# Cross-attention on eight cores: normalisation with the heads put together ahead of the reciprocal, last denominators in a bank of their own, an eviction and a split moved back in the last step

## The chip, the cores and the metric

The kernel runs on all 8 cores of one Trainium2 chip. Each core takes 4 of the 32 batch entries and does the same program on them; nothing is exchanged between cores. The metric is the device time in microseconds of the slowest core. All engine times below are from one profiled execution on its slowest core (core 2), counted from the start of that core's span.

## What is computed

Cross attention of 56 queries over 1500 context rows, 32 heads of width 16, then an output projection, a residual and a layer norm:

```
Q = (hidden_states @ Wq.T + bq)          # 32 x 56 x 512, 32 heads of 16
K = (vision_features @ Wk.T + bk)        # 32 x 1500 x 512
Vv = (vision_features @ Wv.T + bv)
scores = einsum('blhd,bvhd->bhlv', Q, K) / sqrt(16)
attn = softmax(where(mask, scores, -inf))
ctx = einsum('bhlv,bvhd->blhd', attn, Vv).reshape(B, L, H)
x = hidden_states + ctx @ Wo.T + bo
out = (x - mean(x)) / sqrt(var(x) + 1e-05) * ln_g + ln_b
```

The kernel divides by the softmax's sum after the product with V, and adds the bias `bv` there too, since the weights of a row add up to one.

## The kernel before

**Tiling.** A step `t` (0 to 15) is one batch entry and one group of 128 columns (8 heads); `g = t % 4`. A step has four units `u = 4t + j`, each two heads by 56 queries (112 columns) against 1500 keys. For a unit TensorE makes the scores twice: `score_rows(u)` (L424), with keys along the free axis, of which VectorE takes the row maximum (`row_max`, L930 to L934), and `score_keys(u, i)` (L446), with keys on partitions, in three groups i = 0, 1, 2 of four chunks of 125 keys. `turn_max(u)` (L430) turns the maximum into a row, ScalarE's `evict_max` (L737) copies it into the queries, and `exps(u, ...)` (L746) takes the exponential of each group into `p_ring`; `AB` are groups 0 and 1, `C` is group 2. Groups go alternately into two PSUM banks `ps_keys`, so a group waits for the exponential two groups back.

**Products and normalisation.** `times_v(t)` (L467) multiplies the exponentials of step t with V into bank `ps_o`: columns 0 to 55 hold the product of all rows with the first head's queries, 56 to 111 that with the second's, and rows of the wrong head are junk that masks of zeros and ones (`even_mask`, `odd_mask`) take out. `denominators(t)` (L475) adds the sums into columns 112 to 167 of the same bank and raises `pv_done`. `normalise(t)` on VectorE (L956 to L966) then makes `att`, and `att_ready` lets the next `times_v` write the bank. Sums over keys (`chunk_sum`, L942) run on VectorE; in the last step GpSimd makes most of them by trees of additions (L1169 to L1192), and VectorE the last three (`part_sum`, L950).

**Order.** The order of each engine is written out by hand, engine by engine, with semaphores between; nothing is scheduled. For steps 2 to 14 a loop runs the projections of step t, the scores of step t-1 and the products of step t-2 on TensorE. In that loop VectorE does `normalise(t-2)` between `row_max(u+3)` and `chunk_sum(u+2)`.

**The last step** (t = 15, units 60 to 63) is written out apart. V's last piece goes through `project_v(15, ...)` into bank `ps_v` and is copied out by ScalarE's `evict_v(15, 2)` (L731), which raises `v_ready` to its last value, 48. Two readers wait for 48: `times_v(14)`, ahead of its first matmul (`if g % 2 == 0: pe.wait_ge(v_ready, (t + 2) * NV)`), and `out_product(1, 0)`, which writes the bank later. `split_att_lo(2, ...)` on GpSimd (L1145) makes the low part of the attention output of group 2 for `out_product(1, 2)` (L514 to L516). At the very end TensorE runs `times_v(15, 0)`, `times_v(15, 1)`, `last_denominators_first` (waits for four sums of GpSimd and one of VectorE), `times_v(15, 2)`, `last_denominators_rest`, `add_residual` (L522), `out_product(1, 2)` and `out_product(1, 3)` (L509, waits for `att_ready` of step 15); VectorE's statistics and the last scaling follow, and the store of the second half of the rows.

Of the kernel before, what the change touches and what calls it, by code (L numbers as in the profile page):

```python
# [8 lines left out]
ALU = mybir.AluOpType  # L9
# [3 lines left out]
P = 128  # L13
B_ALL, L, S, D = 32, 56, 1500, 512
# [5 lines left out]
T = B * NG  # L20
SC = 125
# [9 lines left out]
PW = 2 * L  # L31
HW = NJ * PW
NX = B * L
NT = 2
TR = NX // NT
SH = 4
NSH = NCH // SH
# [9 lines left out]
def build_program(nc, ctxT, maskT, xT, x_rows, wqT, wkT, wvT, woT, constants, bo, ln_g, ln_b, out):  # L47
    with ExitStack() as ctx:
        def sb(name, shape, dt=F32):
            return ctx.enter_context(nc.sbuf_tensor(name + "_sb", shape, dt))  # L50
# [4 lines left out]
        def sem(name):  # L55
            return ctx.enter_context(nc.semaphore(name))
# [14 lines left out]
        m3 = sb("m3", [P, 2, 3], F32R)  # L71
        ident_r = sb("ident_r", [P, PW], F32R)
        o_rec = sb("o_rec", [P, L])
        o_odd = sb("o_odd", [P, L])
        att = sb("att", [P, NG, NX])
        ones = sb("ones", [P, 2, 32])
# [115 lines left out]
        tail_sum_ready = sem("tail_sum_ready")  # L192
        pv_done = sem("pv_done")
        rec_ready = sem("rec_ready")
        odd_ready = sem("odd_ready")
        even_ready = sem("even_ready")
        att_ready = sem("att_ready")

        wo_hi_ready = sem("wo_hi_ready")
# [53 lines left out]
        def last_sum(j, i):  # L253


            if (j, i) in ((2, 2), (3, 1)):
                return p_sum[0:SC, LAST % 2, j]
            return p_sum[0:SC, (LAST + 1) % 2, ((2, 0), (3, 0), (3, 2)).index((j, i))]


        def key_bank(n):
# [94 lines left out]
        def _(pe):  # L356
# [93 lines left out]
            def times_v(t, i=None):  # L450

                g = t % NG
                if i is None:
                    pe.wait_ge(exp_done, (t + 1) * NJ * NSH)
                else:
                    pe.wait_ge(exp_done, ((t + 1) * NJ - 1) * NSH + i + 1)
                if i is None or i == 0:
                    if t:
                        pe.wait_ge(att_ready, t)
                    if g % 2 == 0:  # L460
                        pe.wait_ge(v_ready, (t + 2) * NV)
                    elif t == LAST:
                        pe.wait_ge(v_ready, T * NV)
                for c in range(NCH) if i is None else range(i * SH, (i + 1) * SH):
                    for j in range(NJ):
                        at = g * P + 32 * j
                        nc.tensor.matmul(  # L467
                            ps_o[32 * j:32 * j + 32, 0:PW], v_sb[0:SC, c, at:at + 32],
                            p_ring[0:SC, (t * NJ + j) % NPR, c],
                            start=(c == 0), stop=(c == NCH - 1), skip_group_check=True)  # L470


            def add_sums(j, sums, first=True, last=True):
                for h in range(2):
                    mm = nc.tensor.matmul(  # L475
                        ps_o[32 * j:32 * j + 32, PW:PW + L], ones[0:SC, h], sums[:, h * L:(h + 1) * L],
                        start=(first and h == 0), stop=(last and h == 1), skip_group_check=True)
                return mm

            def denominators(t):  # L480
                pe.wait_ge(sum_ready, (t + 1) * NJ)
                for j in range(NJ):
                    mm = add_sums(j, p_sum[0:SC, t % 2, j])
                mm.then_inc(pv_done, 1)

            def last_denominators_first():
# [211 lines left out]
        def _(act):  # L698
# [181 lines left out]
            evict_v(LAST, 1)  # L880
            exps(u, AB)
            evict_max(u + 1)
            evict_v(LAST, 2)
            exps(u, C)
            exps(u + 1, AB)
            evict_max(u + 2)
            exps(u + 1, C)
            exps(u + 2, AB)
# [22 lines left out]
        def _(dve):  # L911
# [40 lines left out]

            def normalise(t):
                b, g = divmod(t, NG)
                dve.wait_ge(pv_done, t + 1)
                nc.vector.reciprocal(o_rec[:, :], ps_o[:, PW:PW + L]).then_inc(rec_ready, 1)  # L956
                dve.wait_ge(rec_ready, t + 1)
                nc.vector.scalar_tensor_tensor(
                    out=o_odd[:, :], in0=ps_o[:, L:PW], scalar=odd_mask, in1=o_rec[:, :],
                    op0=ALU.mult, op1=ALU.mult).then_inc(odd_ready, 1)  # L960
                nc.vector.scalar_tensor_tensor(
                    out=ps_o[:, 0:L], in0=ps_o[:, 0:L], scalar=even_mask, in1=o_rec[:, :],
                    op0=ALU.mult, op1=ALU.mult).then_inc(even_ready, 1)
                dve.wait_ge(odd_ready, t + 1)
                dve.wait_ge(even_ready, t + 1)
                nc.vector.scalar_tensor_tensor(  # L966
                    out=att[:, g, b * L:(b + 1) * L], in0=ps_o[:, 0:L], scalar=bv_sb[:, g:g + 1],
                    in1=o_odd[:, :], op0=ALU.add, op1=ALU.add).then_inc(att_ready, 1)

            def split_wk_lo(i):  # L970
                groups = (slice(0, 1), slice(1, NG))[i]
# [127 lines left out]
        def _(pool):  # L1099
# [61 lines left out]
            for j in range(2):  # L1161
# [5 lines left out]
                else:  # L1167
# [6 lines left out]
                pool.wait_ge(tree_step, 3 * j + 3)  # L1174
                nc.gpsimd.tensor_tensor(p_sum[0:SC, LAST % 2, j], tree[:, 0], tree[:, 2],
                                        ALU.add).then_inc(tail_sum_ready, 1)
            split_att_lo(2, slice(TR, NX), 4)
            part = p_ring[0:SC, (LAST * NJ + 2) % NPR]
            pool.wait_ge(exp_done, (LAST * NJ + 2) * NSH + 2)
            pool.wait_ge(tail_sum_ready, 2)  # L1180
# [9 lines left out]
            nc.gpsimd.tensor_tensor(tree[:, 0:2], part[:, 0:2], part[:, 2:4], ALU.add).then_inc(tree_step, 1)  # L1190
            pool.wait_ge(tree_step, 9)
            nc.gpsimd.tensor_tensor(last_sum(3, 0), tree[:, 0], tree[:, 1], ALU.add).then_inc(tail_sum_ready, 1)  # L1192
            pool.wait_ge(ln_loaded, 32)

            pool.wait_ge(yn_ready, 1)
# [50 lines left out]
```

## Time and profile before

| | us |
|---|---|
| median of 3 runs | 481.4 (480.02 to 481.77) |
| the profiled execution, its own time | 481.24 |
| its span, slowest core (core 2) | 479.3 |
| spans of the eight cores | 476.1 to 479.3 |
| TensorE busy on core 2 | 460.4 (96%) |
| VectorE / ScalarE / GpSimd busy | 354.5 / 210.5 / 88.6 (74% / 44% / 18%) |

The time lies 1.9 us above the span of the slowest core. Busy times are shares of the whole span; what an edit is worth is read from the stage in which it stands, by the wait that ends last there.

### The profile page before, as it was taken

To read this page: it belongs to the slowest core of one execution; us is meant where nothing else is said; L and a number is where in the kernel's file an instruction comes from. 1 tells how busy PE (TensorE), PEld (TensorE's weight loads), DVE (VectorE), ACT (ScalarE), POOL (GpSimd) and SP (SyncE) were. 2 spreads that over 40 slices of the span, in tenths; PEclk is the share of its full clock that TensorE was granted. 3 is DMA by queue.
4 is the path that set the end of the run, shared out by engine and by line. 5 is a ranking of instruction groups with operands and counts; after the bars stand their busy time and mean duration, and the time that the engine had idled before them with its cause. 6 is when DMAs were issued, how large, how long until landed. Compare 5 with 4: busy or idle time off the path is not lost. (4 is left out here: it accounts for less than half of the span.)

```text
span 479.3 us, 10927 instructions; the slowest of 8 cores (476.1 to 479.3 us)
## 1 busy us (share of the span) xinstructions
PE 460.4 (96%) x4613; PEld 418.1 (87%) x4613; DVE 354.5 (74%) x405; ACT 210.5 (44%) x404; POOL 88.6 (18%) x67
## 2 busy tenths in 40 slices
PE   1899999999999999999999999999999999999995
PEld 1697989989898998989899898989999798998983
DVE  2554797768777876787787678767867777786975
ACT  3544443465534334455534433355544334344543
POOL 5303000053200000033400000024500000000773
PEclk9999999999999999999999999999999999999999
DMA  7968443538264651558344561637525762442701
GB/s 189 294 176 232 99 98 81 114 97 202 55 131 93 184 114 25 122 120 209 71 101 99 163 129 34 145 75 203 123 61 119 189 147 49 98 98 57 159 3 40
DMA packets 20481, 57.48 MB, mean 120 GB/s; under 512 B 9352, under 2 KB 9480, under 8 KB 20176
## 3 DMA queue, kind: packets, MB, share of 16 engines
q1 hardware_dynamic: 20432, 56.78, 50.5%
q8 instruction: 37, 0.61, 0.5%
q14 instruction: 12, 0.10, 0.1%
HBM read 18.28 MB, written 0.46 MB: 39 GB/s over the span
## 5 line engine op out<-in xcount | busy, mean ns | idle before, releaser
L942 DVE TENSOR_REDUCE p_sum_sb<-p_ring_sb 125x112 f32<-125x1344 f32 x60 | 154.8, 2581 | 58.7 <-ACT p_ring_sb L746 57.4
L930 DVE TENSOR_REDUCE ps_rows<-ps_rows 112x1 f32<-112x1500 f32 x64 | 110.3, 1723 | 12.0 <-PE ps_rows L424 11.8
L746 ACT ACTIVATE p_ring_sb<-ps_keys 125x448 f32<-125x448 f32 x191 | 97.1, 543 | 37.3 <-PE ps_keys L446 35.8
L446 PEld LDWEIGHTS ps_keys<-qt_sb,kk_sb 99*125 99x125 f32 x764 | 97.6, 188 | 5.3 <-ACT p_ring_sb L746 0.4
L446 PE MATMUL ps_keys<-qt_sb,kk_sb 99*125 99x112 f32 x764 | 98.8, 265 | 0.3 <-ACT p_ring_sb L746 0.3
L404 PE MATMUL ps_v<-wv_hi_sb,c_hi_sb 128*125 128x256 f32 x248 | 70.7, 285 | 0.0
L406 PE MATMUL ps_v<-wv_hi_sb,c_lo_sb 128*125 128x256 f32 x248 | 69.8, 281 | 0.0
L405 PE MATMUL ps_v<-wv_lo_sb,c_hi_sb 128*125 128x256 f32 x248 | 69.6, 281 | 0.0
L1115 POOL TENSOR_TENSOR qt_sb<-q_sb,const_sb 96x448 fp32r<-96x448 f32 x16 | 14.9, 931 | 293.2 <-PE ps_keys L446 278.3
L424 PE MATMUL ps_rows<-kk_sb,qt_sb 97*112 97x500 f32 x192 | 56.9, 404 | 0.0
L1103 POOL TENSOR_TENSOR c_lo_sb<-raw_sb,c_hi_sb 128x1000 fp32r<-128x1000 f32 x19 | 40.9, 2154 | 60.6 <-ACT c_hi_sb L705 60.6
L380 PE MATMUL ps_k<-c_hi_sb,wk_hi_sb 128*128 128x500 f32 x120 | 48.6, 405 | 1.5 <-DVE k_lo_sb L922 1.5
L404 PEld LDWEIGHTS ps_v<-wv_hi_sb,c_hi_sb 128*125 128x125 f32 x248 | 46.1, 186 | 1.0
L405 PEld LDWEIGHTS ps_v<-wv_lo_sb,c_hi_sb 128*125 128x125 f32 x248 | 46.2, 186 | 0.7
L381 PE MATMUL ps_k<-c_lo_sb,wk_hi_sb 128*128 128x500 f32 x120 | 46.6, 388 | 0.0
L382 PE MATMUL ps_k<-c_hi_sb,wk_lo_sb 128*128 128x500 f32 x120 | 46.4, 386 | 0.0
L406 PEld LDWEIGHTS ps_v<-wv_hi_sb,c_lo_sb 128*125 128x125 f32 x248 | 46.0, 186 | 0.0
L731 ACT COPY v_sb_sb<-ps_v 125x512 f32<-125x512 f32 x31 | 18.2, 587 | 59.2 <-PE ps_v L406 59.2
L713 ACT ACTIVATE k_hi_sb<-ps_k,const_sb 128x500 fp32r<-128x500 f32 x31 | 21.0, 678 | 50.7 <-DMA kk_sb<-k_hi_sb 31.1
L737 ACT CAST qt_sb<-ps_rows 3x112 fp32r<-3x112 f32 x64 | 15.4, 241 | 61.7 <-PE ps_rows L430 61.0
L467 PEld LDWEIGHTS ps_o<-p_ring_sb,v_sb_sb 125*32 125x32 f32 x1536 | 36.4, 110 | 5.3 <-issue 4.8
L467 PE MATMUL ps_o<-p_ring_sb,v_sb_sb 125*32 125x112 f32 x1536 | 40.5, 260 | 0.0
(125 smaller groups left out, 672.3 us busy)
## 6 DMA issues: line engine op xcount, KB each, us to landing
kk_sb<-k_hi_sb SPq DMA_DIRECT2D x128, 187.5 KB, 3.3
kk_sb<-k_lo_sb SPq DMA_DIRECT2D x64, 187.5 KB, 3.1
raw_sb<-ctxT SPq DMA_DIRECT2D x21, 500.0 KB, 5.9
v_sb_sb<-ctxT SPq DMA_DIRECT2D x3, 500.0 KB, 11.7
p_ring_sb<-wvT SPq DMA_DIRECT2D x2, 512.0 KB, 12.8
p_ring_sb<-wqT SPq DMA_DIRECT2D x1, 1024.0 KB, 14.7
wo_out_sb<-woT SPq DMA_DIRECT2D x1, 1024.0 KB, 7.8
q_sb<-q_nat_sb SPq DMA_DIRECT2D x36, 28.0 KB, 1.9
```

Of the source, the lines that this page charges most:

```text
L380: nc.tensor.matmul(bank, wk_hi[:, g, k], c_hi[:, k, keys], start=(k == 0), stop=False)
L381: nc.tensor.matmul(bank, wk_hi[:, g, k], c_lo[:, k, keys], start=False, stop=False)
L382: mm = nc.tensor.matmul(bank, wk_lo[:, g, k], c_hi[:, k, keys], start=False, stop=(k == KT - 1))
L404: nc.tensor.matmul(bank, hi, wv_hi[:, h, k], start=(k == 0), stop=False)
L405: nc.tensor.matmul(bank, hi, wv_lo[:, h, k], start=False, stop=False)
L406: mm = nc.tensor.matmul(bank, lo, wv_hi[:, h, k], start=False, stop=(k == KT - 1))
L424: mm = nc.tensor.matmul(ps_rows[0:PW, c, 0:SQ], q, kk[0:KR + 1, j, c * SQ:(c + 1) * SQ], start=True, stop=True)
L446: mm = nc.tensor.matmul(key_bank(n)[0:SC, c * PW:(c + 1) * PW], kk[0:KR + 3, j, at:at + SC], q, start=True, stop=True)
L467: nc.tensor.matmul(ps_o[32 * j:32 * j + 32, 0:PW], v_sb[0:SC, c, at:at + 32], p_ring[0:SC, (t * NJ + j) % NPR, c], start=(c == 0), stop=(c ...
L746: nc.scalar.activation(p_ring[0:SC, u % NPR, i * SH:(i + 1) * SH], key_bank(n)[0:SC, 0:SH * PW].rearrange("p (c n) -> p c n", c=SH), ACT.E ...
L930: nc.vector.tensor_reduce(m, ps_rows[0:PW, :, 0:SQ], AX.XY, ALU.max).then_inc(raw_max_ready, 1)
L942: nc.vector.tensor_reduce(p_sum[0:SC, t % 2, j], p_ring[0:SC, u % NPR].rearrange("p c n -> p n c"), AX.X, ALU.add).then_inc(sum_ready, 1)
```

## The change

`normalise` first makes `o_odd` = odd half times its mask, then `o_both` = even half times its mask plus `o_odd`; then the reciprocal of the sums, then `o_odd` = sums times `bv` plus `o_both`, and last `att` = `o_odd` times the reciprocal, with both operands in SBUF. It has five instructions where it had four, and no longer writes `ps_o`. In the last step its first two instructions wait for a new semaphore `products_done`, raised by the last matmul of `times_v(15, 2)`, and only the reciprocal waits for `pv_done`; the sums of that step go to bank 1 of `ps_rows` in place of `ps_o`. `evict_v(15, 2)` moves on ScalarE behind three exponentials, and `split_att_lo(2, ...)` on GpSimd behind the two last trees of sums.

```diff
+        def sums_at(t):
+            return ps_rows[:, 1, 0:L] if t == LAST else ps_o[:, PW:PW + L]
...
     # times_v
+                if t == LAST and i == NSH - 1:
+                    mm.then_inc(products_done, 1)
...
     # add_sums
-                        ps_o[32 * j:32 * j + 32, PW:PW + L], ones[0:SC, h], sums[:, h * L:(h + 1) * L],
+                        sums_at(t)[32 * j:32 * j + 32], ones[0:SC, h], sums[:, h * L:(h + 1) * L],
...
     # ScalarE, last step
             evict_max(u + 1)
-            evict_v(LAST, 2)
             exps(u, C)
             exps(u + 1, AB)
+            evict_v(LAST, 2)
             evict_max(u + 2)
...
     # normalise
-                dve.wait_ge(pv_done, t + 1)
-                nc.vector.reciprocal(o_rec[:, :], ps_o[:, PW:PW + L]).then_inc(rec_ready, 1)
+                if t == LAST:
+                    dve.wait_ge(products_done, 1)
+                else:
+                    dve.wait_ge(pv_done, t + 1)
+                nc.vector.tensor_scalar(o_odd[:, :], ps_o[:, L:PW], odd_mask, None, ALU.mult).then_inc(odd_ready, 1)
+                dve.wait_ge(odd_ready, t + 1)
+                nc.vector.scalar_tensor_tensor(
+                    out=o_both[:, :], in0=ps_o[:, 0:L], scalar=even_mask, in1=o_odd[:, :],
+                    op0=ALU.mult, op1=ALU.add).then_inc(both_ready, 1)
+                dve.wait_ge(both_ready, t + 1)
+                if t == LAST:
+                    dve.wait_ge(pv_done, T)
+                nc.vector.reciprocal(o_rec[:, :], sums_at(t)).then_inc(rec_ready, 1)
+                nc.vector.scalar_tensor_tensor(
+                    out=o_odd[:, :], in0=sums_at(t), scalar=bv_sb[:, g:g + 1], in1=o_both[:, :],
+                    op0=ALU.mult, op1=ALU.add).then_inc(biased_ready, 1)
+                dve.wait_ge(biased_ready, t + 1)
                 dve.wait_ge(rec_ready, t + 1)
-                nc.vector.scalar_tensor_tensor(
-                    out=o_odd[:, :], in0=ps_o[:, L:PW], scalar=odd_mask, in1=o_rec[:, :],
-                    op0=ALU.mult, op1=ALU.mult).then_inc(odd_ready, 1)
-                nc.vector.scalar_tensor_tensor(
-                    out=ps_o[:, 0:L], in0=ps_o[:, 0:L], scalar=even_mask, in1=o_rec[:, :],
-                    op0=ALU.mult, op1=ALU.mult).then_inc(even_ready, 1)
-                dve.wait_ge(odd_ready, t + 1)
-                dve.wait_ge(even_ready, t + 1)
-                nc.vector.scalar_tensor_tensor(
-                    out=att[:, g, b * L:(b + 1) * L], in0=ps_o[:, 0:L], scalar=bv_sb[:, g:g + 1],
-                    in1=o_odd[:, :], op0=ALU.add, op1=ALU.add).then_inc(att_ready, 1)
+                nc.vector.tensor_tensor(att[:, g, b * L:(b + 1) * L], o_odd[:, :], o_rec[:, :],
+                                        ALU.mult).then_inc(att_ready, 1)
...
     # GpSimd, last step
-            split_att_lo(2, slice(TR, NX), 4)
             part = p_ring[0:SC, (LAST * NJ + 2) % NPR]
...
             nc.gpsimd.tensor_tensor(last_sum(3, 0), tree[:, 0], tree[:, 1], ALU.add).then_inc(tail_sum_ready, 1)
+            split_att_lo(2, slice(TR, NX), 4)
```

ScalarE in the last step, before: `evict_max(61)`, the copy of V's last piece out of `ps_v`, then the exponentials of (60, C), (61, A) and (61, B), `evict_max(62)` and (61, C).

```order
L737 CAST qt_sb<-ps_rows 3x112
L731 COPY v_sb_sb<-ps_v 125x2x256
L746 ACTIVATE p_ring_sb<-ps_keys0 125x448
L746 ACTIVATE p_ring_sb<-ps_keys1 125x448
L746 ACTIVATE p_ring_sb<-ps_keys0 125x448
L737 CAST qt_sb<-ps_rows 3x112
L746 ACTIVATE p_ring_sb<-ps_keys1 125x448
```

The same place in the change (line numbers are shifted by 10):

```order
L747 CAST qt_sb<-ps_rows 3x112
L756 ACTIVATE p_ring_sb<-ps_keys0 125x448
L756 ACTIVATE p_ring_sb<-ps_keys1 125x448
L756 ACTIVATE p_ring_sb<-ps_keys0 125x448
L741 COPY v_sb_sb<-ps_v 125x2x256
L747 CAST qt_sb<-ps_rows 3x112
L756 ACTIVATE p_ring_sb<-ps_keys1 125x448
```

The copy of V's last piece stands behind three exponentials where it stood ahead of them.

GpSimd in the last step, before: the last addition of the tree of unit 61, the split of `att` (which writes `wv_lo_sb`, its memory being used anew), then the trees of units 62 and 63.

```order
L1175 TENSOR_TENSOR p_sum_sb<-v_sb_sb 125x112 [waits tree_step]
L1145 TENSOR_TENSOR wv_lo_sb<-att_sb,wv_hi_sb 128x112 [waits att_hi_ready]
L1182 TENSOR_TENSOR v_sb_sb<-p_ring_sb 125x4x112 [waits pv_done,tail_sum_ready,exp_done]
L1184 TENSOR_TENSOR v_sb_sb<-v_sb_sb 125x2x112 [waits tree_step]
L1186 TENSOR_TENSOR p_sum_sb<-v_sb_sb 125x112 [waits tree_step]
L1190 TENSOR_TENSOR v_sb_sb<-p_ring_sb 125x2x112 [waits tail_sum_ready,exp_done]
L1192 TENSOR_TENSOR p_sum_sb<-v_sb_sb 125x112 [waits tree_step]
```

The same place in the change:

```order
L1192 TENSOR_TENSOR p_sum_sb<-v_sb_sb 125x112 [waits tree_step]
L1198 TENSOR_TENSOR v_sb_sb<-p_ring_sb 125x4x112 [waits pv_done,tail_sum_ready,exp_done]
L1200 TENSOR_TENSOR v_sb_sb<-v_sb_sb 125x2x112 [waits tree_step]
L1202 TENSOR_TENSOR p_sum_sb<-v_sb_sb 125x112 [waits tree_step]
L1206 TENSOR_TENSOR v_sb_sb<-p_ring_sb 125x2x112 [waits tail_sum_ready,exp_done]
L1208 TENSOR_TENSOR p_sum_sb<-v_sb_sb 125x112 [waits tree_step]
L1162 TENSOR_TENSOR wv_lo_sb<-att_sb,wv_hi_sb 128x112 [waits att_hi_ready]
```

The split stands behind the five additions of both trees where it stood ahead of them.

VectorE around the last normalisation, before, with the semaphores that each instruction waits for:

```order
L1079 SCALAR_TENSOR_TENSOR nmean_sb<-mv_sb,rstd_sb 112x1 [waits rstd_ready]
L956 RECIPROCAL o_rec_sb<-ps_o 128x56 [waits pv_done]
L958 SCALAR_TENSOR_TENSOR o_odd_sb<-ps_o,const_sb,o_rec_sb 128x56 [waits rec_ready]
L961 SCALAR_TENSOR_TENSOR ps_o<-ps_o,const_sb,o_rec_sb 128x56
L966 SCALAR_TENSOR_TENSOR att_sb<-ps_o,const_sb,o_odd_sb 128x56 [waits even_ready,odd_ready]
L1055 BN_STATS stats_sb<-ps_v 112x6 [waits out_done]
```

The same place in the change:

```order
L1096 SCALAR_TENSOR_TENSOR nmean_sb<-mv_sb,rstd_sb 112x1 [waits rstd_ready]
L969 TENSOR_SCALAR o_odd_sb<-ps_o,const_sb 128x56 [waits products_done]
L971 SCALAR_TENSOR_TENSOR o_both_sb<-ps_o,const_sb,o_odd_sb 128x56 [waits odd_ready]
L977 RECIPROCAL o_rec_sb<-ps_rows 128x56 [waits pv_done,both_ready]
L979 SCALAR_TENSOR_TENSOR o_odd_sb<-ps_rows,const_sb,o_both_sb 128x56
L984 TENSOR_TENSOR att_sb<-o_odd_sb,o_rec_sb 128x56 [waits rec_ready,biased_ready]
L1072 BN_STATS stats_sb<-ps_v 112x6 [waits out_done]
```

The reciprocal stands third where it stood first, and four of the five instructions wait for something where three of the four did.

## Rows read from the trace of the kernel before

**Rows 1.** The page: busy us of each engine, share of the span, xinstructions.

```profile
PE 460.4 (96%) x4613; PEld 418.1 (87%) x4613; DVE 354.5 (74%) x405; ACT 210.5 (44%) x404; POOL 88.6 (18%) x67
```

**Rows 2.** The chain that ended last: start us, us, engine, tile, line.

```profile
465.52 0.39 POOL wv_lo_sb L1145
...
468.41 0.68 POOL v_sb_sb L1190
...
469.16 0.44 POOL p_sum_sb L1192
...
470.21 0.80 PE ps_o L467 x28
...
471.35 1.04 PE ps_v L522 x2
```

**Rows 3.** Timeline of weight loads, tail: start, us, operation, [idle before <-releaser].

```profile
469.64 0.36 PEld L475 LDWEIGHTS ps_o<-p_sum_sb,ones_sb 125*32 125x32 f32 x18 [0.43 <-POOL p_sum_sb L1192]
...
472.47 0.18 PEld L516 LDWEIGHTS ps_v<-wk_hi_sb,wv_lo_sb 128*112 128x112 f32 x1
472.83 0.29 PEld L509 LDWEIGHTS ps_v<-wo_out_sb,att_sb 128*112 128x112 f32 x2 [0.18 <-DVE att_sb L966]
```

**Rows 4.** Timeline of TensorE's matmuls at the same place.

```profile
472.70 0.41 PE L516 MATMUL ps_v<-wk_hi_sb,wv_lo_sb 128*112 128x512 f32 x1
472.94 1.02 PE L509 MATMUL ps_v<-wo_out_sb,att_sb 128*112 128x512 f32 x2
```

**Rows 5.** Timeline of ScalarE in the last step.

```profile
455.21 0.59 ACT L731 COPY v_sb_sb<-ps_v 125x512 f32<-125x512 f32 x1
455.69 0.99 ACT L746 ACTIVATE p_ring_sb<-ps_keys 125x448 f32<-125x448 f32 x2
456.97 0.55 ACT L746 ACTIVATE p_ring_sb<-ps_keys 125x448 f32<-125x448 f32 x1 [0.30 <-PE ps_keys L446]
...
467.01 0.98 ACT L746 ACTIVATE p_ring_sb<-ps_keys 125x448 f32<-125x448 f32 x2 [0.37 <-PE ps_keys L446]
```

**Rows 6.** Timeline of TensorE's matmuls, same stretch, and an undisturbed pair later.

```profile
455.48 0.54 PE L446 MATMUL ps_keys<-qt_sb,kk_sb 99*125 99x112 f32 x4
456.29 0.65 PE L446 MATMUL ps_keys<-qt_sb,kk_sb 99*125 99x112 f32 x4 [0.27 <-ACT p_ring_sb L746]
...
457.60 2.51 PE L467 MATMUL ps_o<-p_ring_sb,v_sb_sb 125*32 125x112 f32 x96
...
461.55 0.98 PE L446 MATMUL ps_keys<-qt_sb,kk_sb 99*125 99x112 f32 x8
```

**Rows 7.** Timeline of VectorE, last step: behind normalisation 14, then around the last.

```profile
463.30 1.73 DVE L930 TENSOR_REDUCE ps_rows<-ps_rows 112x1 f32<-112x1500 f32 x1 [1.49 <-PE ps_rows L424]
...
470.36 0.16 DVE L1079 SCALAR_TENSOR_TENSOR nmean_sb<-mv_sb,rstd_sb 112x1 f32<-112x1 f32 x1
471.39 0.51 DVE L956 RECIPROCAL o_rec_sb<-ps_o 128x56 f32<-128x56 f32 x1 [0.86 <-PE ps_o L475]
...
472.50 0.28 DVE L966 SCALAR_TENSOR_TENSOR att_sb<-ps_o,const_sb,o_odd_sb 128x56 f32<-128x56 f32 x1
```

**Rows 8.** Timeline of VectorE around one normalisation in the loop.

```profile
250.84 0.50 DVE L956 RECIPROCAL o_rec_sb<-ps_o 128x56 f32<-128x56 f32 x1
251.37 0.28 DVE L958 SCALAR_TENSOR_TENSOR o_odd_sb<-ps_o,const_sb,o_rec_sb 128x56 f32<-128x56 f32 x1
251.56 0.28 DVE L961 SCALAR_TENSOR_TENSOR ps_o<-ps_o,const_sb,o_rec_sb 128x56 f32<-128x56 f32 x1
251.94 0.28 DVE L966 SCALAR_TENSOR_TENSOR att_sb<-ps_o,const_sb,o_odd_sb 128x56 f32<-128x56 f32 x1
252.62 2.56 DVE L942 TENSOR_REDUCE p_sum_sb<-p_ring_sb 125x112 f32<-125x1344 f32 x1 [0.40 <-ACT p_ring_sb L746]
```

**Rows 9.** VectorE's next row maximum behind that normalisation: its last instruction.

```profile
257.04 0.16 DVE L934 SCALAR_TENSOR_TENSOR m_sb<-ps_rows,m_sb 112x1 fp32r<-112x1 f32 x1
```

**Rows 10.** TensorE's matmul that turns this maximum.

```profile
257.84 0.22 PE L430 MATMUL ps_rows<-ident_r_sb,m_sb 112*3 112x112 f32 x1
```

More of the change, by code:

```diff
@@ L73, in build_program @@
         o_rec = sb("o_rec", [P, L])
+        o_both = sb("o_both", [P, L])
         o_odd = sb("o_odd", [P, L])
@@ L194, in build_program @@
         rec_ready = sem("rec_ready")
+        products_done = sem("products_done")
+        both_ready = sem("both_ready")
+        biased_ready = sem("biased_ready")
         odd_ready = sem("odd_ready")
-        even_ready = sem("even_ready")
         att_ready = sem("att_ready")
@@ L466, in times_v @@
                         at = g * P + 32 * j
-                        nc.tensor.matmul(
+                        mm = nc.tensor.matmul(
                             ps_o[32 * j:32 * j + 32, 0:PW], v_sb[0:SC, c, at:at + 32],
@@ L470, in times_v, with add_sums @@
                             start=(c == 0), stop=(c == NCH - 1), skip_group_check=True)
-            def add_sums(j, sums, first=True, last=True):
+                if t == LAST and i == NSH - 1:
+                    mm.then_inc(products_done, 1)
+            def add_sums(j, sums, first=True, last=True, t=LAST):
                 for h in range(2):
                     mm = nc.tensor.matmul(
-                        ps_o[32 * j:32 * j + 32, PW:PW + L], ones[0:SC, h], sums[:, h * L:(h + 1) * L],
+                        sums_at(t)[32 * j:32 * j + 32], ones[0:SC, h], sums[:, h * L:(h + 1) * L],
                         start=(first and h == 0), stop=(last and h == 1), skip_group_check=True)
@@ L482, in denominators @@
                 for j in range(NJ):
-                    mm = add_sums(j, p_sum[0:SC, t % 2, j])
+                    mm = add_sums(j, p_sum[0:SC, t % 2, j], t=t)
                 mm.then_inc(pv_done, 1)
```

## The prediction

> **What bounds the kernel now.** I read the page first: TensorE is busy for 460.4 us, 96% of the span [rows 1]. So an edit elsewhere is worth only what it takes off a gap of TensorE, or off the few us behind its last matmul. I then read the chain that ended last: it begins on GpSimd with the split that the change moves (0.39 us from 465.52), goes through GpSimd's two trees to the last sum at 469.16 to 469.60, and from there through TensorE's products [rows 2]. Third, the timelines of the last step, engine by engine, for the places where TensorE stood. There are three: the weight load of the first denominators, 0.43 us idle behind GpSimd's sum; the weight load of the last output product, 0.18 us idle behind VectorE's `att` [rows 3]; and the second key group of unit 61, 0.27 us behind an exponential [rows 6]. Each part of the change aims at one of them, and each must be asked what is late next. Together they are under 1 us of 481.24 us, the profiled execution's own time.
>
> **Part 1, the eviction behind three exponentials.** Before, ScalarE copies V's last piece at 455.21 and begins the exponential of (60, C) 0.48 us later, at 455.69 [rows 5]. It ends at 455.69 + 0.55 = 456.24 (0.55 is the length of a single one), and TensorE's group (61, 1), which waits for it, starts at 456.29 [rows 6]: 0.05 us from an end to a start. In the change this exponential starts at 455.21 and ends at 455.76, so the group may start at 455.81. TensorE itself is ready a little later: two groups without a wait take 0.98 us where one takes 0.54 [rows 6], so the second follows 0.44 us behind the first, at 455.92. The group gains 456.29 - 455.92 = 0.37 us, and `score_rows(62)` and the start of `times_v(14)` could move with it, the latter from 457.60 to 457.23.
>
> But `times_v(14)` waits for the last value of `v_ready`, and the copy that raises it is now late. The keys of (61, 1) end at 455.92 + 0.54 = 456.46, and ScalarE begins (61, B) 0.03 us behind that, as it does before (456.29 + 0.65, then 456.97 [rows 5, 6]): 456.49. The copy follows at the spacing of two ScalarE instructions, 0.44 (0.99 less 0.55 for the pair) to 0.48: 456.93 to 456.97. It takes 0.59 us, so `v_ready` is 48 at 457.52 to 457.56, and 0.05 us later, at 457.57 to 457.61, TensorE may start. It started at 457.60. So the **0.37 us won at the exponentials is given back at `times_v(14)`**: I count 0, with bounds of a loss of 0.1 (the wait keeps the weight loads from being fetched ahead) and a gain of 0.37 (if the copy were early enough). Everything behind `times_v(14)` stays where it was. The other reader of `v_ready`, `out_product(1, 0)`, stands behind `times_v(14)` on the same engine and waits for nothing more.
>
> **Part 2, the split behind the trees.** GpSimd runs from the split to its last sum without a wait for another engine [rows 2]. The tree of unit 63 would begin at 468.41 - 0.39 = 468.02, and the exponential that it reads ends at about 467.01 + 0.55 = 467.56 [rows 5], so it is not late next. The last sum then ends at 469.60 - 0.39 = 469.21. TensorE's weight load of the denominators was ready at 469.64 - 0.43 = 469.21 [rows 3]. Both are now ready at once; with 0.05 us from an end to a start the load goes at 469.26 in place of 469.64. That is **0.38 us**, and at most 0.43 since TensorE itself is late next. The split now ends near 469.6, and its reader, `out_product(1, 2)`, stands on TensorE behind the last denominators, which end at 471.35 - 0.38 = 470.97 [rows 2]. So the move costs nothing; it would cost up to its own 0.39 us if that cover of 1.3 us were gone.
>
> **Part 3, the last normalisation.** It matters only if `att` comes later than TensorE needs it. Now: the matmul of the last product starts 0.24 us behind that of L516 [rows 4], which is about the spacing of the matmuls around it, so the idle of 0.18 us on the weight load is hidden under a running matmul; `att` is just in time, ending at 472.78 for a load at 472.83 [rows 3, 7]. An earlier `att` wins nothing, a later one costs its lateness.
>
> In the change TensorE needs it 0.38 us earlier: a load at 472.45. `products_done` comes with the end of `times_v(15, 2)`, before at 470.21 + 0.80 = 471.01 [rows 2], now at 470.63; VectorE is free since 470.52 (470.36 + 0.16 [rows 7]) and starts 0.04 us later, at 470.67. The steps, with starts of one behind another read from the loop [rows 8]: an instruction that waits for one result of the one ahead starts 0.03 us behind its end (250.84 + 0.50, then 251.37); one that waits for two, 0.10 us (251.56 + 0.28, then 251.94); one that waits for nothing starts 0.09 us before that end (251.37 + 0.28, then 251.56). The first mask takes 0.28 as an instruction of the same shape: `o_both` at 470.67 + 0.31 = 470.98. The reciprocal has two waits: 470.98 + 0.38 = 471.36; the denominators are done by then, at 470.97. The bias follows at 471.36 + 0.51 - 0.09 = 471.78, the last product at 471.78 + 0.28 + 0.10 = 472.16.
>
> Its form, two SBUF operands of 56 columns, is not in the trace. Bounds: 0.16 for a single column [rows 9], 0.28 for 56 columns with an operand in PSUM [rows 8]. I take 0.22, midway. `att` ends at 472.38 (472.32 to 472.44), and the load can go at 472.43. TensorE wants it at 472.45: **0**. The bounds are a loss of 0.04 by that price, 0.16 if the bias also has to wait for the reciprocal's end (0.03 behind it in place of 0.09 ahead), and no gain, since an early `att` wins nothing. The fifth instruction eats what the early start of the first two gains: behind the denominators 472.38 - 470.97 = 1.41 us are left, against 472.78 - 471.35 = 1.43 before.
>
> The Trainium skill ("VectorE: DVE Perf Modes", on the errata) gives an fp32 `tensor_tensor` of N columns as (N + 151)/0.96 ns, an estimate of 0.216 us here; no row shows this shape, and with it the sum would stay the same.
>
> **Part 4, fifteen other normalisations.** By the same spacings one lasts 0.31 + 0.31 + 0.41 + 0.38 + 0.22 = 1.63 us in the loop (one wait ahead of the reciprocal, which takes 0.50 there), where it lasted 251.94 + 0.28 - 250.84 = 1.38: **0.25 us more**. In 13 steps like that of rows 8 VectorE stands 0.40 us behind it, for an exponential, and this hides the 0.25. If it did not, the sum and the row maximum behind it would move by the rest; that maximum is ready at 257.20 and turned at 257.84 [rows 9, 10], so another 0.5 us is covered. Behind normalisation 14 VectorE waits 1.49 us for TensorE [rows 7], behind 13 about as long. The consumer of `att`, the next `times_v`, comes a step later. I count 0.
>
> **The sum.** 0 + 0.38 + 0 + 0 = 0.38 us less: 480.86 against the execution's own 481.24. The median of the three runs is 481.4, 0.16 above it; against that I expect 481.0 us, 0.08% less. Three runs of one kernel lie 1.75 us apart, and about 0.5% (2.4 us) is what a measurement of this kernel can tell from no change: the forecast is "the same".
>
> **The rivals.** *The eviction's gain stays*: if ScalarE's copy raises `v_ready` by 457.2, `times_v(14)` keeps its 0.37 us, and the sum is 0.75: 480.5 for the execution, 480.65 against the median. For it speaks only that the two orders need not use the same spacings; against it that three exponentials are ahead of the copy, and the last of them cannot start before TensorE's own group ends.
>
> *The change does nothing*: another of the waits at the denominators, or a late `att`, takes the 0.38 back: 481.4. `att` is the candidate, since it has no slack: a last normalisation 0.4 us longer than reckoned does it.
>
> *The loop's normalisation comes onto the path*, and the kernel is slower. The rule that bears on it first by rows: fifteen times a fifth instruction of 0.16 to 0.28 us, in a queue that stands only 0.40 us at this place [rows 8]. Place: VectorE between `row_max(u+3)` and `chunk_sum(u+2)`; decisive point: a normalisation longer by 0.40 + 0.5 = 0.9 us (in place of 0.25), from which `turn_max` of the next step waits on TensorE, 13 times. At 1.2 us longer this costs 0.3 × 13 = 3.9 us: 485.3. It would need waits between instructions of one engine to cost 0.3 us each; the loop's rows show 0.03 to 0.10. The Trainium skill ("VectorE: DVE Perf Modes", "Rules for kernel authors") speaks against the change here: of chained operations it says to "Minimize op *count*, not sems". By that rule alone 16 more operations of 0.22 us would be 3.5 us, an estimate of 484.9; the trace has cover for 15 of them.
>
> **How the numbers follow.** Forecast, 480.7 to 481.2 against the median: 0.60. Eviction's gain stays: 0.12. Nothing, or a loss of some tenths in `att`: 0.23. Loop's normalisation on the path: 0.05. The predicted time is the forecast's, 481.0. The first three cases lie between 480.6 and 481.7 and are all within 0.5%; to these the runs add their own scatter of 1.75 us around a median, so I reach from 479.4 to 482.2, which leaves out the slow case. Faster by over 0.5%: 0.03 (scatter alone), slower: 0.05, within: 0.92.
>
> **What would show it.** In the changed trace: no idle, or under 0.1 us, at (61, 1), and an idle of 0.3 to 0.4 us on TensorE at `times_v(14)`, released by ScalarE's copy; the split no longer in the chain; the load of the first denominators within 0.1 us of readiness; the reciprocal of the last step about 0.4 us behind the denominators' end and `att` 1.4 us behind it; behind the loop's normalisations 0.15 us idle in place of 0.40. Wrong would be: no wait at `times_v(14)` (part 1 is then a gain), a reciprocal that starts with the denominators (the masks were hidden), or waits of TensorE on the row maximum in the loop.

## The result, and the profile after

The changed kernel takes 482.55 us (median of 17 runs, lowest 481.71); the kernel before, on the same chip, 479.9 us (17 runs). The ratio is **1.0047, 95% interval 1.0034 to 1.006**: slower by 0.47%, some 2.3 us, where the prediction had "the same" and a range that ended at 482.2. Two of the 17 runs (527.92 and 530.4 us, with a granted clock of 0.85 to 0.90 on four cores) are left out of the ratio, as such runs are out of all ratios and medians below. The forecast stood on the median of three runs, 481.4; against the 479.9 of seventeen its 0.4 us less would have been 479.5, so the miss is some 3 us and not the 1.5 that the two times show. The profiled execution took 482.54 us; its slowest core is core 5.

First the page (span; busy us, share, instructions; shares of the chain that ended last).

```profile
span 480.7 us, 10944 instructions; the slowest of 8 cores (478.8 to 480.7 us)
...
PE 461.5 (96%) x4613; PEld 419.2 (87%) x4613; DVE 360.8 (75%) x421; ACT 210.7 (44%) x404; POOL 88.8 (18%) x67
...
PE 86%; DVE 10%; DMA 2%; ACT 1%; issue 1%; SPq 0%; ACTq 0%; DVEq 0%
```

VectorE has 16 instructions more, as expected, but 6.3 us more of busy time [rows 1]. Sixteen at 0.22 us would be 3.5. So the new instruction is read next, in the groups of VectorE kept apart by form (busy us, mean ns of one | idle ahead), and then by its line (shortest / median / longest in ns).

```profile
L984 DVE TENSOR_TENSOR att_sb<-o_odd_sb,o_rec_sb 128x56 f32<-128x56 f32 x16 | 8.3, 522 | 0.5
```

```profile
L984 DVE TENSOR_TENSOR att_sb<-o_odd_sb,o_rec_sb x16: 216/218/1677, 85.7 to 473.3; 128x56 f32<-128x56 f32 x16
```

Its mean of 522 ns hides several prices: 0.22 us in twelve steps, 1.67 to 1.68 in three, and 0.72 in the last. The chain of waits (start us, us, engine, tile, line) shows where the long ones stand; at 224.91 and 336.42 it has the same again.

```profile
110.17 1.65 DVE ps_rows L940
...
113.35 1.67 DVE att_sb L984
115.02 2.54 DVE p_sum_sb L952
117.56 1.65 DVE ps_rows L940
...
224.91 1.67 DVE att_sb L984
...
336.42 1.68 DVE att_sb L984
```

VectorE's timeline around the first of them, and around the next normalisation that is not disturbed:

```profile
112.11 0.27 DVE L969 TENSOR_SCALAR o_odd_sb<-ps_o,const_sb 128x56 f32<-128x56 f32 x1
...
112.72 0.51 DVE L977 RECIPROCAL o_rec_sb<-ps_o 128x56 f32<-128x56 f32 x1
113.14 0.17 DVE L979 SCALAR_TENSOR_TENSOR o_odd_sb<-ps_o,const_sb,o_both_sb 128x56 f32<-128x56 f32 x1
113.35 1.67 DVE L984 TENSOR_TENSOR att_sb<-o_odd_sb,o_rec_sb 128x56 f32<-128x56 f32 x1
114.94 2.62 DVE L952 TENSOR_REDUCE p_sum_sb<-p_ring_sb 125x112 f32<-125x1344 f32 x1
...
141.79 0.22 DVE L984 TENSOR_TENSOR att_sb<-o_odd_sb,o_rec_sb 128x56 f32<-128x56 f32 x1
142.35 2.57 DVE L952 TENSOR_REDUCE p_sum_sb<-p_ring_sb 125x112 f32<-125x1344 f32 x1 [0.34 <-ACT p_ring_sb L756]
```

GpSimd's timeline, in that step and in the last one, and ScalarE's exponential of that step:

```profile
112.80 2.14 POOL L1120 TENSOR_TENSOR c_lo_sb<-raw_sb,c_hi_sb 128x1000 fp32r<-128x1000 f32 x1 [5.51 <-ACT c_hi_sb L715]
...
466.26 0.42 POOL L1192 TENSOR_TENSOR p_sum_sb<-v_sb_sb 125x112 f32<-125x112 f32 x1
466.82 1.16 POOL L1198 TENSOR_TENSOR v_sb_sb<-p_ring_sb 125x448 f32<-125x448 f32 x1
...
472.65 1.27 POOL L1213 TENSOR_TENSOR q_nat_sb<-q_nat_sb 112x512 f32<-112x512 f32 x1 [1.74 <-ACT q_nat_sb L916]
```

```profile
113.33 0.55 ACT L756 ACTIVATE p_ring_sb<-ps_keys 125x448 f32<-125x448 f32 x1
```

The long `att` ends at 113.35 + 1.67 = 115.02, 0.08 us behind the end of GpSimd's split of the context (112.80 + 2.14 = 114.94), which was running when it began. On all eight cores the same three products begin under a split, take 1.66 to 1.68 us and end 0.07 to 0.08 us behind it. The reading that the experiments below test: the new instruction, whose two operands lie in SBUF, **waits until the GpSimd instruction that is running is through**. (Every GpSimd instruction met here reads SBUF; no run tells whether one that only writes it would be waited for.) Behind it the chunk sum, whose exponential on ScalarE ended at 113.33 + 0.55 = 113.88, starts at 114.94 and without idle time ahead of it; an undisturbed one starts 0.03 us behind its exponential, so it is 1.03 us late. The row maximum comes late, and TensorE stands. TensorE's matmuls that turn the maximum, three in a row, before (first fence) and after, with the eviction's place in the last step behind them (matmuls; idle and releaser in brackets):

```profile
113.11 0.22 PE L430 MATMUL ps_rows<-ident_r_sb,m_sb 112*3 112x112 f32 x1
...
119.41 0.22 PE L430 MATMUL ps_rows<-ident_r_sb,m_sb 112*3 112x112 f32 x1
...
126.90 0.22 PE L430 MATMUL ps_rows<-ident_r_sb,m_sb 112*3 112x112 f32 x1
```

```profile
112.81 0.22 PE L437 MATMUL ps_rows<-ident_r_sb,m_sb 112*3 112x112 f32 x1
...
119.64 0.21 PE L437 MATMUL ps_rows<-ident_r_sb,m_sb 112*3 112x112 f32 x1 [0.32 <-DVE m_sb L944]
...
127.29 0.23 PE L437 MATMUL ps_rows<-ident_r_sb,m_sb 112*3 112x112 f32 x1
...
456.51 0.98 PE L453 MATMUL ps_keys<-qt_sb,kk_sb 99*125 99x112 f32 x8
...
458.75 2.51 PE L474 MATMUL ps_o<-p_ring_sb,v_sb_sb 125*32 125x112 f32 x96 [0.53 <-ACT v_sb_sb L741]
```

From one turn to the next TensorE takes 6.83 us there instead of 6.30, and 7.64 instead of 7.48 for the unit behind it (7.65 and 7.49 by the rounded starts): 0.53 + 0.16 = 0.69 us in each of these steps, **3 × 0.69 = 2.07 us**. Waits of TensorE on the row maximum in the loop were the last of the prediction's signs of being wrong.

The rows of the last step that answer to [rows 5], ScalarE, to [rows 3], the weight loads, and to [rows 7], VectorE:

```profile
456.23 0.55 ACT L756 ACTIVATE p_ring_sb<-ps_keys 125x448 f32<-125x448 f32 x1
457.15 0.98 ACT L756 ACTIVATE p_ring_sb<-ps_keys 125x448 f32<-125x448 f32 x2 [0.38 <-PE ps_keys L453]
458.02 0.59 ACT L741 COPY v_sb_sb<-ps_v 125x512 f32<-125x512 f32 x1
```

```profile
470.58 0.36 PEld L485 LDWEIGHTS ps_rows<-p_sum_sb,ones_sb 125*32 125x32 f32 x18 [0.23 <-POOL p_sum_sb L1208]
...
474.05 0.27 PEld L519 LDWEIGHTS ps_v<-wo_out_sb,att_sb 128*112 128x112 f32 x2 [0.47 <-DVE att_sb L984]
```

```profile
472.02 0.28 DVE L969 TENSOR_SCALAR o_odd_sb<-ps_o,const_sb 128x56 f32<-128x56 f32 x1 [0.36 <-PE ps_o L474]
...
472.64 0.51 DVE L977 RECIPROCAL o_rec_sb<-ps_rows 128x56 f32<-128x56 f32 x1
473.07 0.17 DVE L979 SCALAR_TENSOR_TENSOR o_odd_sb<-ps_rows,const_sb,o_both_sb 128x56 f32<-128x56 f32 x1
473.27 0.72 DVE L984 TENSOR_TENSOR att_sb<-o_odd_sb,o_rec_sb 128x56 f32<-128x56 f32 x1
```

The first two key groups of unit 61 run as one pair (456.51), the wait stands at `times_v(14)` (458.75), the first denominators wait 0.23 us instead of 0.43, and the last `att` takes 0.72 us: GpSimd's scaling runs to 473.92, and `att` ends at 473.99, 0.07 behind it.

To add it up I cut the span of every profiled execution at the same events, TensorE's turns and the first instructions of the stages of the last step; each figure is the median of the eight cores, worked out from the starts of such rows (after, core 5: the turn of unit 61 is at 455.71, `times_v(14)` at 458.75: 3.04).

| stage, us | before | after | difference |
|---|---|---|---|
| loop: turn of unit 8 to turn of unit 61 | 361.9 | 364.3 | +2.4 |
| to `times_v(14)` | 2.90 | 3.04 | +0.14 |
| to the first denominators of the last step | 12.04 | 11.84 | -0.20 |
| to the residual's product | 1.63 | 1.64 | +0.01 |
| to the last output product | 1.65 | 1.83 | +0.18 |
| to the last statistics | 1.06 | 1.15 | +0.09 |
| to the end of VectorE's work | 2.63 | 2.62 | -0.01 |

The sum is +2.6 us, against 2.65 between the medians and some 2.3 by the ratio.

### The profile page after: what moved, and what is told of

The parts are those of the page before. It is cut to its first block, busy times and chain, and to the rows that moved or that the text cites. A ratio compares the mean times of both kernels' runs of the same rounds, so it can differ in the third digit from the quotient of the medians.

```text
span 480.7 us, 10944 instructions; the slowest of 8 cores (478.8 to 480.7 us)
## 1 busy us (share of the span) xinstructions
PE 461.5 (96%) x4613; PEld 419.2 (87%) x4613; DVE 360.8 (75%) x421; ACT 210.7 (44%) x404; POOL 88.8 (18%) x67
## 4 chain that ended last, share of the span: by engine, by line
PE 86%; DVE 10%; DMA 2%; ACT 1%; issue 1%; SPq 0%; ACTq 0%; DVEq 0%
PE ps_keys L453 15%; PE ps_rows L431 9%; PE ps_o L474 8%; PE ps_k L387 6%; PE ps_k L389 6%; PE ps_k L388 6%; PE ps_v L411 5%; PE ps_v L412 5%; PE ps_v L413 5%; DVE p_sum_sb L952 3%; DVE ps_rows L940 3%; PE ps_k L411 3%; PE ps_v L388 3%; PE ps_v L389 3%; PE ps_k L412 3%; PE ps_k L413 3%
```

## The experiments

**Theory.** The last instruction of the new normalisation waits for GpSimd because both operands lie in SBUF. **Rivals:** the fifth instruction (more work in VectorE's queue); a moved step; the spacing of the new semaphores.

**The operand alone.** In the changed kernel, one operand is put back into PSUM; the instructions, their number, waits and order stay.

```diff
-                    out=o_odd[:, :], in0=sums_at(t), ...
+                    out=ps_o[:, 0:L], in0=sums_at(t), ...
...
-                nc.vector.tensor_tensor(att[:, g, b * L:(b + 1) * L], o_odd[:, :], o_rec[:, :],
+                nc.vector.tensor_tensor(att[:, g, b * L:(b + 1) * L], ps_o[:, 0:L], o_rec[:, :],
```

> The changed kernel with one edit: the bias step writes its result into the product bank in PSUM, so the last product reads one operand from PSUM and one from SBUF; five instructions as in the change. Theory (a VectorE instruction with two SBUF operands waits for a running GpSimd instruction that reads SBUF): the last product takes 0.2 to 0.3 us in all 16 places, in place of 1.67 in three steps and 0.72 in the last; the stretch from the turn of unit 8 to that of unit 61 falls from 364.3 to 361.9 to 362.2 us, the tail from the turn of unit 61 to VectorE's end from 22.12 to about 21.85; in all about 2.5 us less than the change, 0 to 0.1% above before. Rival 1 (the fifth instruction lengthens VectorE's queue): the stretch stays at 364.3, the ratio at 1.0047. Rival 2 (the moves of the last step cost it): both stretches stay.

Measured: 479.7 us against 480.26 of the kernel before, ratio 0.9981 [0.9966, 0.9996]. The line, and the rows of GpSimd and VectorE in the step of 113 us (the slowest core of each profile here and below, unless another is named):

```profile
L984 DVE TENSOR_TENSOR att_sb<-ps_o,o_rec_sb x16: 216/217/217, 86.5 to 472.1; 128x56 f32<-128x56 f32 x16
...
113.63 2.15 POOL L1120 TENSOR_TENSOR c_lo_sb<-raw_sb,c_hi_sb 128x1000 fp32r<-128x1000 f32 x1 [5.51 <-ACT c_hi_sb L715]
...
114.20 0.22 DVE L984 TENSOR_TENSOR att_sb<-ps_o,o_rec_sb 128x56 f32<-128x56 f32 x1
```

The product takes its 0.22 us beside the same split, as in all 16 steps. The loop falls from 364.3 to 362.3 and the stages behind the residual's product to 1.65 and 1.06, as before. With five instructions and all the waits in place, the loss is gone: the number of instructions and the spacing are out as main causes.

**Two SBUF operands in the kernel before.** The even half goes to a new tile `o_even` in SBUF; there are still four instructions, and none is moved.

```diff
-                    out=ps_o[:, 0:L], in0=ps_o[:, 0:L], scalar=even_mask, in1=o_rec[:, :],
+                    out=o_even[:, :], in0=ps_o[:, 0:L], scalar=even_mask, in1=o_rec[:, :],
...
-                    out=att[:, g, b * L:(b + 1) * L], in0=ps_o[:, 0:L], scalar=bv_sb[:, g:g + 1],
+                    out=att[:, g, b * L:(b + 1) * L], in0=o_even[:, :], scalar=bv_sb[:, g:g + 1],
```

> The kernel before with one edit: the even half goes to an SBUF tile in place of PSUM, so the last of the four instructions of a normalisation reads two SBUF operands. No instruction is added and nothing is moved. Theory: in steps where GpSimd splits the next batch entry's context (the normalisations near 113, 225 and 336 us) this instruction takes about 1.7 us in place of 0.28; TensorE then stands 0.5 us and runs 0.16 us slower behind it, three times: 363.9 us from the turn of unit 8 to that of unit 61 in place of 361.9, and 0.1 us in the tail; ratio to before about 1.0042. Rival 1 (the fifth instruction) and rival 2 (the moves): no change, ratio 1.000.

Measured: 482.26 us against 480.26, ratio 1.005 [1.0031, 1.007], and a loop of 364.3 us as in the change: its loss in the loop, out of one operand.

```profile
L967 DVE SCALAR_TENSOR_TENSOR att_sb<-o_even_sb,const_sb,o_odd_sb x16: 275/276/1829, 85.3 to 473.3; 128x56 f32<-128x56 f32 x16
...
112.60 2.15 POOL L1104 TENSOR_TENSOR c_lo_sb<-raw_sb,c_hi_sb 128x1000 fp32r<-128x1000 f32 x1 [5.51 <-ACT c_hi_sb L706]
...
113.00 1.82 DVE L967 SCALAR_TENSOR_TENSOR att_sb<-o_even_sb,const_sb,o_odd_sb 128x56 f32<-128x56 f32 x1
```

Again it ends (114.82) 0.07 us behind the split (114.75).

**A shorter GpSimd instruction.** In the changed kernel, the split of the context is issued as four instructions of 128x250, and in a second kernel as two of 128x500 (there the loop is `for k in (slice(0, 2), slice(2, KT))`); the counts that others wait for are multiplied to match.

```diff
-                nc.gpsimd.tensor_tensor(c_lo[:, :, keys], piece(b, i), c_hi[:, :, keys].bitcast(F32),
-                                        ALU.subtract).then_inc(c_lo_ready, 1)
+                for k in range(KT):
+                    tt = nc.gpsimd.tensor_tensor(c_lo[:, k, keys], piece(b, i)[:, k], c_hi[:, k, keys].bitcast(F32),
+                                                 ALU.subtract)
+                    tt.then_inc(c_lo_ready, 1)
```

> The changed kernel with GpSimd's split of a context piece (1000 columns, 2.15 us) as four instructions of 250 columns. Theory, if the wait is for the GpSimd instruction that runs (held until it ends): the last product waits only for the rest of a short instruction, under 0.65 us, so it takes under 0.9 us in the three steps in place of 1.67; VectorE is then late by under 0.4 us, which the slack of 0.5 us ahead of the turn of the maximum covers; the stretch from the turn of unit 8 to that of unit 61 falls to 361.9 to 362.4 us, ratio to before about 1.001 (the tail keeps its 22.12). If instead both engines share the way to SBUF and each is only slowed, the last product still takes about 1.7 us and the ratio stays at 1.0047.

> The changed kernel with GpSimd's split of a context piece as two instructions of 500 columns. A dose: the last product reaches VectorE about 0.55 us behind the start of GpSimd's work. With one instruction of 2.15 us it took 1.67, with four it took 0.22. If it waits for the GpSimd instruction that runs to end its reading, it now takes 0.6 to 0.8 us in the three steps, and TensorE does not stand behind it (0.34 us idle and 0.5 us of slack cover it): 362.3 us in the loop. If the wait has to do with the whole work of GpSimd and not with an instruction, it takes 1.6 us again; if pieces of any size let VectorE in, 0.22.

Four pieces: 480.99 us against 480.26, ratio 1.0006 [0.999, 1.0023]. Two pieces: 479.97 us, one execution beside a median of 480.2. The step of 113 us with four pieces (first fence) and with two (core 0):

```profile
113.42 2.62 POOL L1121 TENSOR_TENSOR c_lo_sb<-raw_sb,c_hi_sb 128x250 fp32r<-128x250 f32 x4 [4.70 <-ACT c_hi_sb L715]
...
113.97 0.22 DVE L984 TENSOR_TENSOR att_sb<-o_odd_sb,o_rec_sb 128x56 f32<-128x56 f32 x1
```

```profile
111.67 2.28 POOL L1121 TENSOR_TENSOR c_lo_sb<-raw_sb,c_hi_sb 128x500 fp32r<-128x500 f32 x2 [5.27 <-ACT c_hi_sb L715]
...
112.22 0.69 DVE L984 TENSOR_TENSOR att_sb<-o_odd_sb,o_rec_sb 128x56 f32<-128x56 f32 x1
```

One, two and four pieces give 1.67, 0.69 and 0.22 us: the wait lasts to the end of the GpSimd instruction that is running, not of the whole split. With two pieces the product ends 0.07 us behind the first piece; with four, the piece that is running ends 0.14 us ahead of the product, which takes its own 0.22, and the pieces that follow do not hold it up. The last step, whose scaling was left whole, still shows 0.70 to 0.73 us in both kernels. The loop is 362.3 in both.

**The parts by themselves.** The new normalisation alone (the changed kernel with both moves undone), the eviction's move alone and the split's move alone (each in the kernel before, as in the change's diff).

```diff
     # the new normalisation alone: the two moves undone
+            evict_v(LAST, 2)
             exps(u, C)
             exps(u + 1, AB)
-            evict_v(LAST, 2)
...
+            split_att_lo(2, slice(TR, NX), 4)
             part = p_ring[0:SC, (LAST * NJ + 2) % NPR]
...
-            split_att_lo(2, slice(TR, NX), 4)
```

> The changed kernel with both moves of the last step undone (the eviction ahead of the three exponentials, the split ahead of the trees); the normalisation and the bank as in the change. Theory: the stretch from the turn of unit 8 to that of unit 61 stays at 364.3 us; in the tail the eviction's loss and the split's gain go: 2.91 us from the turn of unit 61 to the first product of step 14 (3.04 in the change), 12.04 from there to the last step's denominators (11.84), and from the residual to the last product 1.64 to 1.85 by whether the last product still meets GpSimd's scaling. Rival 2 (the moves cost the 2 us): the stretch falls to 361.9.

> The kernel before with the change's move of the eviction alone. Theory: TensorE no longer waits at the second key group of unit 61 but at the products of step 14, for the copy: 3.04 us from the turn of unit 61 to these products as in the change (2.91 before), 12.04 from there to the denominators, tail 22.04, loop 361.9. If the move is free, 2.91 or less.

> The kernel before with the change's move of the split alone. Theory: 2.91 us from the turn of unit 61 to the products of step 14, 11.84 from there to the denominators (12.04 before, 11.65 if the move were worth its whole 0.39), 1.64 and 1.06 behind, since the last normalisation has no instruction with two SBUF operands; tail 21.7, loop 361.9.

One execution each: 483.97 us (beside a median of 480.26), and 479.81 and 479.22 (beside 480.2). The first says little by its time: its slowest core is at the turn of unit 8 only at 92.92 us, the others at 88.8 to 90.5. By the stages, the normalisation alone has the loop at 364.3 to 364.7 and the rest as before but for 1.12 instead of 1.06 to the last statistics, where its last `att` meets GpSimd's scaling (0.51 to 0.53 us); the eviction alone makes `times_v(14)` 3.03 where it was 2.90; the split alone the denominators 11.84 where they were 12.04. Either move leaves the loop at 361.92 on the cores that lose least. Others have up to 362.15 with the eviction and up to 362.68 with the split, and what they have more lies in units 11 and 49; so it does on core 2 of the kernel before, which has 362.95 with 1.01 us more in unit 49.

**The moves, placed by what was learnt.** The old normalisation; the eviction goes between the exponentials of (60, C) and (61, A), the split behind the trees, and the tree of unit 62 gets memory of its own, so that its first addition need not wait for the tree of unit 61.

```diff
-            evict_v(LAST, 2)
             exps(u, C)
+            evict_v(LAST, 2)
             exps(u + 1, AB)
...
-            split_att_lo(2, slice(TR, NX), 4)
...
+            other = v_sb[0:SC, 6:10, 0:PW]
...
-            pool.wait_ge(tail_sum_ready, 2)
...
-            nc.gpsimd.tensor_tensor(tree[:, 0:4], part[:, 0:4], part[:, 4:8], ALU.add).then_inc(tree_step, 1)
+            nc.gpsimd.tensor_tensor(other, part[:, 0:4], part[:, 4:8], ALU.add).then_inc(tree_step, 1)
...
             nc.gpsimd.tensor_tensor(last_sum(3, 0), tree[:, 0], tree[:, 1], ALU.add).then_inc(tail_sum_ready, 1)
+            split_att_lo(2, slice(TR, NX), 4)
```

> The kernel before with its normalisation kept and three edits in the last step: the eviction between the exponentials of (60, C) and (61, A), the split behind the trees as in the change, and the tree of unit 62 in a buffer of its own, so that its first addition does not wait for the last addition of the tree before. By all theories the loop stays at 361.9 us. Theory for the last step: the eviction's copy ends by about 456.3 on the time axis of before, ahead of what times_v(14) needs, so 2.91 us from the turn of unit 61 to these products become 2.54; the split's 0.39 comes off in full: 12.04 to the denominators become 11.65; no VectorE instruction has two SBUF operands, so 1.64 and 1.06 behind them stay. Tail 21.15 in place of 21.91, time 0.16% below before, about what 5 rounds can just tell. Rival: the exponentials of (61, A) and (61, B) become late and TensorE waits for them: the tail gains only the split's part, 21.5.

Measured: 478.73 us against 480.2, ratio **0.9962 [0.9942, 0.9983]**: 0.38% faster than the kernel before, and so ahead of the changed one. TensorE, ScalarE and GpSimd on its core 5:

```profile
454.47 2.51 PE L467 MATMUL ps_o<-p_ring_sb,v_sb_sb 125*32 125x112 f32 x96
...
453.00 0.58 ACT L731 COPY v_sb_sb<-ps_v 125x512 f32<-125x512 f32 x1
453.46 1.00 ACT L746 ACTIVATE p_ring_sb<-ps_keys 125x448 f32<-125x448 f32 x2
...
461.97 0.42 POOL L1175 TENSOR_TENSOR p_sum_sb<-v_sb_sb 125x112 f32<-125x112 f32 x1
462.35 1.16 POOL L1181 TENSOR_TENSOR v_sb_sb<-p_ring_sb 125x448 f32<-125x448 f32 x1
```

The copy is through at 453.58, so `times_v(14)` waits for nothing (2.44 from the turn, 2.90 before). The tree's first addition starts 0.04 us ahead of the last one's end (462.35 against 462.39), and the denominators take 11.67. From the turn of unit 61 to the end this is 21.06 us against 21.91, so 0.85 of the 1.8 us of the ratio; the rows show no more, and 0.85 us (0.18%) lies at the near end of the interval.

## Why the prediction was wrong

**Part 4 failed, and it carries most of the result** (the loop has 2.4 of the 2.6 us). It priced the last product at 0.22 us with bounds of 0.16 to 0.28, taken from rows that were near in shape but had an operand in PSUM, and counted fifteen of them as covered. In twelve the 0.22 held (0.216 to 0.220 us, as the estimate of 0.216 that the prediction cites), and the normalisation took 1.47 us (140.54 to 142.01 in the undisturbed step above) instead of the part's 1.63, mostly since the bias took 0.17 us and not 0.28. In three the product took 1.67, and there the normalisation lasted 115.02 - 112.11 = 2.91 us, 1.53 longer than the 1.38 of before. The cover itself was about right: 0.53 of the 1.53 reached TensorE, so it held 1.0 us, where the part had worked out 0.9. The place was that of the slow rival (VectorE ahead of the chunk sum, the turn waits); its mechanism, dearer waits between instructions, and its count of thirteen were not.

The rows that would have shown it lay in the profile of before, in the groups by form and on one core's timeline (core 2), where VectorE shares the split of the context with GpSimd:

```profile
L915 DVE TENSOR_TENSOR c_lo_sb<-v_sb_sb,c_hi_sb 128x1000 fp32r<-128x1000 f32 x2 | 3.8, 1923 | 3.6 <-ACT c_hi_sb L705 3.6
L915 DVE TENSOR_TENSOR c_lo_sb<-raw_sb,c_hi_sb 128x1000 fp32r<-128x1000 f32 x2 | 2.4, 1201 | 1.4 <-ACT c_hi_sb L705 1.4
```

```profile
13.55 2.15 POOL L1103 TENSOR_TENSOR c_lo_sb<-raw_sb,c_hi_sb 128x1000 fp32r<-128x1000 f32 x1 [6.92 <-ACT c_hi_sb L705]
...
14.68 2.08 DVE L915 TENSOR_TENSOR c_lo_sb<-v_sb_sb,c_hi_sb 128x1000 fp32r<-128x1000 f32 x1 [3.46 <-ACT c_hi_sb L705]
```

One operation, one shape, both operands in SBUF, and means of 1923 and 1201 ns. The one of 2.08 us began under a GpSimd split that ran to 15.70. The tile read is not the reason: core 7 of the same profile meets no split, and its four take 1.20 us whichever tile they read, while on the other cores the twelve that begin under a split and wait for it end 1.05 to 1.07 us behind it. The rows thus held an upper bound for the product: its own 0.22 plus whatever is left of GpSimd's 2.14.

A rule for it exists: the Trainium skill ("SBUF — State Buffer", "Who interferes with whom") says that a VectorE instruction with two SBUF inputs contends with a GpSimd instruction that reads SBUF, that the port they share is an exclusive lock, and that the order of issue decides who waits. The traces agree (1.67 beside the split, 0.22 without it, 0.22 beside it with one operand in PSUM). The rule that the prediction weighed instead, fewer operations, named the right sign for another reason: the second experiment loses as much without an added operation.

**Part 1, right in kind, short in size.** The wait moved to `times_v(14)`, as the steps had it; the loss is 0.13 to 0.14 us where the bound was 0.1. The start comes 0.14 us behind the copy's end (458.75 against 458.61), not the 0.05 reckoned.

**Part 2, right in kind, half in size.** 0.20 us instead of 0.38. The term that was mis-sized is GpSimd's queue without the split: unit 62's first addition waits for the end of the last addition of unit 61's tree, and starts 0.14 us behind it (466.68, then 466.82). Before, the split filled this gap: from 465.52 [rows 2], the end of that last addition, to this row

```profile
465.86 1.15 POOL L1182 TENSOR_TENSOR v_sb_sb<-p_ring_sb 125x448 f32<-125x448 f32 x1
```

are 0.34 us, so the move takes 0.34 - 0.14 = 0.20 us off. With memory of its own the addition starts without it, and the stage gains 0.37.

**Part 3 failed by the same price.** The spacing was right: the reciprocal 0.62 us behind the first mask (reckoned 0.69) and the bias 0.43 behind the reciprocal (0.42). But `att` took 0.72 instead of 0.22 beside GpSimd's scaling, and the last load waits 0.47 us for it. That costs 0.18 + 0.09 us; with the operand in PSUM it costs nothing, as forecast.

**Open.** Some 0.35 us of the loop's 2.4 stay when the wait is taken away. The cores that lose least show it: 361.92 us before and with either move alone, 362.27 in the first experiment and with two or four pieces; the second, with four instructions, leaves the like (2.4 - 2.07). It comes as the same few hundredths in the same units of every pair of steps (0.06 us more in unit 19, 0.03 less in unit 20), with no idle time of TensorE ahead of the matmuls where it grows. What makes it was not tried. The six kernels that have it differ from the one before in the normalisation, but each also has one SBUF tile more (`o_both` or `o_even`), so the place of the tiles in memory is a rival. Nor do the timed ratio of the first experiment (about 0.9 us faster than before) and its stages (0.3 us longer) agree; the difference is of the size of the runs' scatter.

## What to carry to other kernels

Price an added VectorE instruction by where its operands lie and by what GpSimd runs at that time, not by its shape alone; two groups of one form with different means are the sign to look for. Keep one operand in PSUM, or the GpSimd instruction short, where the two can meet. And when a move takes a step out of a queue, ask who else reads what the step makes, and which gap it was filling.

## What the runs showed that I had not expected

The product ends 0.07 to 0.08 us behind the GpSimd instruction that it waits for, whatever that one's length (1.67 us for the whole split, 0.69 for a half, 0.72 beside the scaling of 1.27), and a `SCALAR_TENSOR_TENSOR` waits as a `TENSOR_TENSOR` does (1.82). In the kernel before, the waiting split of 1.20 us ended 16.76 - 15.70 = 1.06 us behind GpSimd, the product of 0.22 us 0.08 behind it: in both, 0.14 us less than the instruction takes by itself (for the `SCALAR_TENSOR_TENSOR` of 0.28 us it is 0.20). A stand of TensorE that makes a unit 0.53 us longer also costs 0.16 us in the unit behind it (7.64 against 7.48); why was not followed.
